# Moving time steps, decays and their spread tiles from VectorE to GpSimd, and splitting four down products with GpSimd's low parts

## What was changed

Of the time steps VectorE keeps the first operations (to `dts`), now at step 24 in place of 31. GpSimd does the rest of the polynomial, the clip, the decays and their high and low parts from its step 25 on, 17 operations a block, and makes the four spread tiles at steps 26 to 29 in place of 32 and 33. The down products of pairs 26 to 29 become three fp32r passes: the weights are split once by GpSimd, ScalarE copies each `prod` to a high part at its step p + 2, and GpSimd subtracts it to get the low part at its step p + 3; `ph` and `pl` have three buffers each. The split products wait for their low part. The weights of the split pairs are stored last, so that they are next to each other.

```diff
-DEPTH = 7
+DEPTH, PARTS = 7, 3
+LOW_BY_VECTOR = []
+LOW_BY_POOL = [26, 27, 28, 29]
+SPLIT = sorted(LOW_BY_VECTOR + LOW_BY_POOL)
...
+        NS = len(SPLIT)
+        ORDER = [p for p in range(1, NP + 1) if p not in SPLIT] + SPLIT
         dn = sb("dn", [P, NP, D])
+        dn_hi, dn_lo = sb("dn_hi", [P, NS, D], F32R), sb("dn_lo", [P, NS, D], F32R)
...
+        ph, pl = sb("ph", [P, PARTS, T], F32R), sb("pl", [P, PARTS, T], F32R)
...
-        WHEN = {"c_parts": [7], "cum": [4], "taps": [2, 3, 3, 4, 4, 5], "xc": [5, 7], "spread": [32, 32, 33, 33], "decay": [6], "stats": [12],
-                "xn": [15], "xl": [16], "dt": [22], "dt_exp": [23], "dt_rest": [31], "route": [22, 23],
+        WHEN = {"c_parts": [7], "cum": [4], "taps": [2, 3, 3, 4, 4, 5], "xc": [5, 7], "spread": [26, 27, 28, 29], "decay": [6], "stats": [12],
+                "xn": [15], "xl": [16], "dt": [22], "dt_exp": [23], "dt_rest": [24], "dt_made": [25], "route": [22, 23],
...
-        dt_step, dt_exp = signal("dt_step_done", 8 + len(LN_ODD)), signal("dt_exp_ready", 1)
+        dt_made = signal("time_steps_made", 2 * len(LN_ODD))
+        dt_step, dt_exp = signal("dt_step_done", 5), signal("dt_exp_ready", 1)
...
+        high_ready = signal("high_part_ready", NS)
+        low_by_vector = signal("low_part_by_vector_ready", max(1, len(LOW_BY_VECTOR)))
+        low_by_pool = signal("low_part_by_pool_ready", max(1, len(LOW_BY_POOL)))
...
         def after_use(eng, b, p):
 
-            if p >= DEPTH:
-                down_done.wait(eng, b, p - DEPTH)
+            q = p - DEPTH if p >= DEPTH else max(q for q in range(1, NQ) if (q - p) % DEPTH == 0)
+            b = b if p >= DEPTH else b - 1
+            if q in SPLIT:
+                wait_low(eng, b, q)
             else:
-                down_done.wait_previous(eng, b, max(q for q in range(NQ) if (q - p) % DEPTH == 0))
+                down_done.wait(eng, b, q)
+
+        def wait_low(eng, b, p):
+
+            if p in LOW_BY_POOL:
+                low_by_pool.wait(eng, b, LOW_BY_POOL.index(p))
+            else:
+                low_by_vector.wait(eng, b, LOW_BY_VECTOR.index(p))
+
+        def after_parts_use(eng, b, k):
+
+            if k >= PARTS:
+                down_done.wait(eng, b, SPLIT[k - PARTS])
+            else:
+                down_done.wait_previous(eng, b, SPLIT[max(m for m in range(NS) if (m - k) % PARTS == 0)])
+
+        def make_low(eng, b, p, done):
+
+            k = SPLIT.index(p)
+            high_ready.wait(eng, b, k)
+            after_parts_use(eng, b, k)
+            eng.tensor_tensor(pl[:, k % PARTS, :], prod[:, p % DEPTH, :], ph[:, k % PARTS, :].bitcast(F32),
+                              ALU.subtract).then_inc(done.sem, 1)
...
+                yield WHEN["dt_made"][0]
+
+                dt_step.wait(pool, b)
+                pool.tensor_tensor(dtq[:, :, :], dts[:, :, :], dts[:, :, :], ALU.mult).then_inc(dt_made.sem, 1)
+                dt_made.wait(pool, b, 0)
+                pool.tensor_scalar(dtl[:, :, :], dtq[:, :, :], 0.25 ** (LN_ODD[0] // 2) / LN_ODD[0],
+                                   0.25 ** (LN_ODD[1] // 2) / LN_ODD[1], ALU.mult, ALU.add).then_inc(dt_made.sem, 1)
+                for n, odd in enumerate(LN_ODD[2:]):
+                    dt_made.wait(pool, b, 1 + 2 * n)
+                    pool.tensor_tensor(dtl[:, :, :], dtl[:, :, :], dtq[:, :, :], ALU.mult).then_inc(dt_made.sem, 1)
+                    dt_made.wait(pool, b, 2 + 2 * n)
+                    pool.tensor_scalar(dtl[:, :, :], dtl[:, :, :], 0.25 ** (odd // 2) / odd, None, ALU.add).then_inc(dt_made.sem, 1)
+                dt_made.wait(pool, b, 2 * len(LN_ODD) - 3)
+                pool.tensor_tensor(dtl[:, :, :], dtl[:, :, :], dts[:, :, :], ALU.mult).then_inc(dt_made.sem, 1)
+                dt_made.wait(pool, b, 2 * len(LN_ODD) - 2)
+                xdt_ready.wait_previous(pool, b)
+                pool.tensor_scalar(dt_[:, :, :], dtl[:, :, :], DT_MIN, DT_MAX, ALU.max, ALU.min).then_inc(dt_made.sem, 1)
+                dt_made.wait(pool, b)
+                filled["cum"].wait_previous(pool, b)
+                if first(b):
+                    pool.wait_ge(s_setup, 3)
+                pool.tensor_tensor(da[:, :, :], dt_[:, :, :], neg_a[:, :].unsqueeze(1).to_broadcast([P, J, H]), ALU.mult)\
+                    .then_inc(da_step.sem, 1)
+                da_step.wait(pool, b, 0)
+                pool.tensor_scalar(da_hi[:, :, :], da[:, :, :], 1.0, None, ALU.mult).then_inc(da_step.sem, 1)
+                pool.tensor_scalar(da_pair[0:HALF_P, :, :], da[0:HALF_P, :, :], 1.0, None, ALU.mult).then_inc(da_step.sem, 1)
+                da_step.wait(pool, b, 2)
+                pool.tensor_tensor(da_pair[HALF_P:P, :, :], da[0:HALF_P, :, :], da_hi[0:HALF_P, :, :].bitcast(F32),
+                                   ALU.subtract).then_inc(da_step.sem, 1)
+                da_step.wait(pool, b, 3)
+                pool.tensor_tensor(da_lo[:, :, :], da[:, :, :], da_hi[:, :, :].bitcast(F32), ALU.subtract).then_inc(da_step.sem, 1)
                 for j in range(J):
                     yield WHEN["spread"][j]
...
                 for p in range(NQ + 1):
                     if p == 3 and b:
                         add_residual(b - 1)
+                    if p - 3 in LOW_BY_POOL:
+                        make_low(pool, b, p - 3, low_by_pool)
                     mixer.advance(p)
                 mixer.advance(LAST)
 
             Mixer(enter(0)).advance(LAST)
+            for i in range(2):
+                pool.wait_ge(s_down[i], 16)
+            pool.tensor_scalar(dn_hi[:, :, :], dn[:, NP - NS:, :], 1.0, None, ALU.mult).then_inc(s_down_parts, 1)
+            pool.wait_ge(s_down_parts, 1)
+            pool.tensor_tensor(dn_lo[:, :, :], dn[:, NP - NS:, :], dn_hi[:, :, :].bitcast(F32), ALU.subtract)\
+                .then_inc(s_down_parts, 1)
             for b in range(NB - 1):
                 experts(b, Mixer(merge(scan(b), enter(b + 1))))
...
+            def high(b, p):
+
+                k = SPLIT.index(p)
+                prod_ready.wait(act, b, p)
+                after_parts_use(act, b, k)
+                act.activation(ph[:, k % PARTS, :], prod[:, p % DEPTH, :], ACT.Copy).then_inc(high_ready.sem, 1)
+
             def gate(b):
 
                 down_done.wait(act, b)
@@ -742,6 +827,8 @@
                 for p in range(begun, NQ):
                     if p:
                         activate(b, p)
+                    if p - 2 in SPLIT:
+                        high(b, p - 2)
...
                     dve.reciprocal(dtr[:, :, :], dtr[:, :, :]).then_inc(dt_step.sem, 1)
                     dt_step.wait(dve, b, 3)
+                    dt_made.wait_previous(dve, b)
                     dve.tensor_tensor(dts[:, :, :], dtr[:, :, :], dtu[:, :, :], ALU.mult).then_inc(dt_step.sem, 1)
-                    dt_step.wait(dve, b, 4)
-                    dve.scalar_tensor_tensor(dtq[:, :, :], dts[:, :, :], 0.25, dts[:, :, :], ALU.mult, ALU.mult)\
-                        .then_inc(dt_step.sem, 1)
-                    dt_step.wait(dve, b, 5)
-                    dve.tensor_scalar(dtl[:, :, :], dtq[:, :, :], 1.0 / LN_ODD[0], None, ALU.mult).then_inc(dt_step.sem, 1)
-                    for n, odd in enumerate(LN_ODD[1:]):
-                        dt_step.wait(dve, b, 6 + n)
-                        dve.scalar_tensor_tensor(dtl[:, :, :], dtl[:, :, :], 1.0 / odd, (dtq if odd > 1 else dts)[:, :, :],
-                                                 ALU.add, ALU.mult).then_inc(dt_step.sem, 1)
-                    dt_step.wait(dve, b, 6 + len(LN_ODD) - 1)
-                    xdt_ready.wait_previous(dve, b)
-                    dve.tensor_scalar(dt_[:, :, :], dtl[:, :, :], DT_MIN, DT_MAX, ALU.max, ALU.min).then_inc(dt_step.sem, 1)
-                    dt_step.wait(dve, b, 6 + len(LN_ODD))
-                    filled["cum"].wait_previous(dve, b)
-                    spread_ready.wait_previous(dve, b)
-                    dve.tensor_tensor(da[:, :, :], dt_[:, :, :], neg_a[:, :].unsqueeze(1).to_broadcast([P, J, H]), ALU.mult)\
-                        .then_inc(da_step.sem, 1)
-                    da_step.wait(dve, b, 0)
-                    dve.tensor_copy(da_hi[:, :, :], da[:, :, :]).then_inc(da_step.sem, 1)
-                    da_step.wait(dve, b, 1)
-                    dve.tensor_tensor(da_lo[:, :, :], da[:, :, :], da_hi[:, :, :].bitcast(F32), ALU.subtract).then_inc(da_step.sem, 1)
-                    dve.tensor_copy(da_pair[0:HALF_P, :, :], da[0:HALF_P, :, :]).then_inc(da_step.sem, 1)
-                    dve.tensor_tensor(da_pair[HALF_P:P, :, :], da[0:HALF_P, :, :], da_hi[0:HALF_P, :, :].bitcast(F32),
-                                      ALU.subtract).then_inc(da_step.sem, 1)
-                    dve.sem_inc(dt_step.sem, 1)
...
+                    dt_made.wait(dve, b)
...
+                if p in SPLIT:
+                    k = SPLIT.index(p)
+                    wait_low(pe, b, p)
+                    if b == 0 and k == 0:
```

(21 more changed lines are left out.)

## The program it belongs to

```python
def reference(x, ...):
    xn = layernorm(x)                                  # x: (8, 512, 128)
    s = ssd(xn)                                        # below
    g = silu(ffn(xn))
    return x + s * g

# ssd: proj = xn @ W_in.T -> z, x_conv, B, C, dt_raw
    xc = silu(causal_conv(x_conv, conv_w))             # 4 taps
    dt = clip(softplus(dt_raw + dt_bias), 1e-4, 0.5)   # time steps, (tokens, 4 heads)
    log_dA = -exp(A_log) * dt                          # decays
    # y: scan over the tokens with states decayed by exp(log_dA)
    y = rmsnorm(y) * silu(z);  return y @ W_out.T

# ffn: top 8 of 64 experts per token, weights cw by sigmoid
    shared = silu(x @ Ws_up) @ Ws_down
    h = silu(einsum('td,edf->etf', x, W_up))           # E 64, F 64
    y = einsum('etf,efd->etd', h, W_down)
    return shared + einsum('etd,te->td', y, cw)
```

## Baseline

| what | before |
|---|---|
| time, median of 3 runs | 571.22 us (571.12 to 571.49) |
| the profiled execution's own time | 571.41 us |
| its span | 569.6 us |
| TensorE busy | 557.2 us, 98% |
| VectorE busy | 381.5 us, 67% |
| GpSimd busy | 315.2 us, 55% |
| ScalarE busy | 304.7 us, 53% |
| TensorE's share of the chain that ended last | 95% |
| down products (L1246), share of that chain | 38% |
| TensorE's granted clock, all 40 slices | 9 (90% or more of full speed) |

### Its profile

One profiled execution on the slowest core, in us unless ns is written; L12 is line 12 of the kernel. 1 busy time (PEld: TensorE's weight loads), 2 busy tenths in 40 slices (PEclk: granted clock), 3 DMA queues, 4 the chain that ended last, 5 costly groups with the idle time before them and its releaser, 6 DMA issues.

```text
span 569.6 us, 8410 instructions
## 1 busy us (share of the span) xinstructions
PE 557.2 (98%) x2402; PEld 384.7 (68%) x2402; DVE 381.5 (67%) x953; ACT 304.7 (53%) x623; POOL 315.2 (55%) x434
## 2 busy tenths in 40 slices
PE   6989999999999999999999999999999999999996
PEld 5857766677566776667756777666766677566763
DVE  3897486865866658766577747677486765865543
ACT  4882465834476363753649237483465734475332
POOL 4268816386183852649434692537817386182950
PEclk9999999999999999999999999999999999999999
DMA  7463325442156323544244432543225532156320
GB/s 254 173 213 142 127 75 193 150 166 108 51 187 214 135 74 106 182 168 165 75 138 148 168 129 75 177 158 139 110 77 191 187 138 83 51 200 203 135 88 18
DMA packets 28893, 79.36 MB, mean 139 GB/s; under 512 B 3120, under 2 KB 9648, under 8 KB 28592
## 3 DMA queue, kind: packets, MB, share of 16 engines
q1 hardware_dynamic: 28128, 78.53, 39.8%
q10 hardware_dynamic: 720, 0.30, 0.2%
HBM read 75.67 MB, written 3.15 MB: 138 GB/s over the span
## 4 chain that ended last, share of the span: by engine, by line
PE 95%; ACT 2%; DVE 2%; issue 1%; POOL 1%; POOLq 0%; DVEq 0%; ACTq 0%
PE bank L1246 38%; PE bank L1077 13%; PE bank L1079 12%; PE bank L1078 12%; PE bank L1187 5%; PE bank L1171 2%; PE bank L1198 2%; PE bank L1155 1%; PE bank L1163 1%; PE bank L1150 1%; PE bank L1140 1%; PE bank L1277 1%; PE bank L1192 1%; PE bank L1142 1%; PE bank L1141 1%
## 5 line engine op out<-in xcount | busy, mean ns | idle before, releaser
L1246 PE MATMUL bank<-prod,dn 128*128 128x512 f32 x512 | 246.8, 592 | 0.0
L1015 DVE TENSOR_TENSOR prod<-bank,cwb 128x512 f32<-128x512 f32 x256 | 172.4, 683 | 86.8 <-ACT bank L729 79.1
L729 ACT ACTIVATE bank<-bank 128x512 f32<-128x512 f32 x264 | 146.8, 580 | 50.1 <-PE bank L1079 48.8
L1077 PE MATMUL bank<-xl,up_hi 128*128 128x512 f32 x264 | 148.2, 561 | 2.2 <-DVE prod L1015 1.8
L1246 PEld LDWEIGHTS bank<-prod,dn 128*128 128x128 f32 x512 | 95.7, 189 | 56.0 <-issue 41.2
L1079 PE MATMUL bank<-xh,up_hi 128*128 128x512 f32 x264 | 104.2, 395 | 0.0
L1078 PE MATMUL bank<-xh,up_lo 128*128 128x512 f32 x264 | 103.6, 393 | 0.0
L532 POOL TENSOR_TENSOR mix<-decay,smask 128x512 f32<-128x512 f32 x32 | 42.2, 1318 | 69.3 <-DVE smask L945 69.1
L521 POOL TENSOR_TENSOR spread_pair<-upper_pair,da_pair 128x256 fp32r<-128x256 f32 x32 | 20.0, 626 | 95.4 <-DVE da_pair L863 95.4
L1077 PEld LDWEIGHTS bank<-xl,up_hi 128*128 128x128 f32 x264 | 50.0, 189 | 28.1 <-issue 16.3
L1078 PEld LDWEIGHTS bank<-xh,up_lo 128*128 128x128 f32 x264 | 50.2, 190 | 21.8 <-issue 20.1
(11 more groups left out here) (154 smaller groups left out, 839.2 us busy)
## 6 DMA issues: line engine op xcount, KB each, us to landing
cwb<-cw_rows SPq DMA_DIRECT2D x127, 512.0 KB, 4.2
x_tok<-x SPq DMA_DIRECT2D x8, 256.0 KB, 2.9
dn<-w_down SPq DMA_DIRECT2D x2, 1024.0 KB, 12.3
x_res<-x_t SPq DMA_DIRECT2D x8, 256.0 KB, 2.6
out<-S SPq DMA_DIRECT2D x8, 256.0 KB, 4.3
landing<-w_up SPq DMA_DIRECT2D x3, 512.0 KB, 10.0
cw_rows<-cws SPq DMA_DIRECT2D x16, 64.0 KB, 2.1
prod<-w_up SPq DMA_DIRECT2D x1, 512.0 KB, 7.8
```

The costliest lines, as they stand in the source:

```text
L729: act.activation(hid[:, :], hid[:, :], ACT.Silu).then_inc(u_read.sem, 1)
L1015: dve.tensor_tensor(prod[:, p % DEPTH, :], u_bank(b, p)[:, :], cwb[:, i % BLOCKS, k % 2, :], ALU.mult)\
L1077: pe.matmul(out_, lhs_hi, rhs_lo, start=start, stop=False)
L1246: pe.matmul(bank[Y_BANK][:, :], dn[:, k, :], prod[:, p % DEPTH, :], start=False, stop=(p == NP))\
```

## Timing with the edit

The kernel now needs 10.4% more time.

The changed kernel takes 630.3 us (630.2 to 631.5) against 571.2 us: 1.104 times as long, 95% interval 1.102 to 1.106. The profiled execution itself took 631.5 us, its span is 629.8 us.

What follows compares the result with a forecast made beforehand. TensorE was taken to bound the kernel, busy 98% of the span. 571.2 + 55 (seven blocks losing 7.9 us each) - 0.7 (last block) = 625.5 us; with 5 us for the clock, 631 us predicted, 613 to 656 in 8 of 10 cases.

Steps and rivals of the forecast that it cites:

- The walk through GpSimd's list: After GpSimd's last gating at 282.65: small operations, spread tiles, low parts in order; last split product ends near 300.5.
- The wait of TensorE: At pair 26, wanted at 288.76, the low part lands at 294.1, so TensorE waits 5.3 us.
- The small operations: GpSimd's 17 time-step and decay operations after its last gating, 0.28 us from start to start, take 4.8 us.
- The clock: TensorE's granted clock may fall from 2.4 GHz in part of each block; 5 us allowed, priced by no row.
- The saving of 0.17 us a product: Split down product 0.69 us against 0.86 us in float32; 5.4 us for 32 products if parts were always ready.
- The strongest case for a gain: Each GpSimd low part lands ahead of its product, leaving only the saving: 565.8 us; chance of faster 0.03.
- VectorE's relief: Some 2.5 us less VectorE work a block, off the chain, since TensorE hardly waits for VectorE.

Runs made afterwards that it cites:

- the move alone: Changed kernel with all down products in float32; time steps, decays and spread tiles stay on GpSimd from step 25 on: 574.2 us, 1.005 times the kernel before.
- the split alone: Kernel before plus split down products of pairs 26 to 29 with GpSimd's low parts; time steps and spread tiles as before: 582.5 us, 1.020 times.

## Review

### Why the prediction was right, and where its steps missed

**The cause.** The changed kernel takes 630.3 us against 571.2 because GpSimd works off its list in order: 17 small time-step and decay operations (5.3 us), three spread tiles (5.3 us), and only then the first low part, for which TensorE stands still 5.3 us in each of the seven blocks that prepare another; a fourth tile and three more low parts follow before the last split product can start. With the four spread tiles put behind the low parts, and nothing else changed, the kernel took 580.3 us: 50.0 of the 59.1 us are the places of the spread tiles. There the 17 small operations stood ahead of the first low part as before, and TensorE did not wait at that product; no run took them out alone. Of the 9.1 us that stayed, 5.9 us are TensorE's wait for the routing weights, whose last operation took VectorE 1.40 us beside a low part on GpSimd, in place of 0.42. Nor does either half of the change cost the 59.1 us by itself: the move alone cost 3.0 us and the split alone 11.3 us, 14.3 us together. What neither does by itself is put the long list ahead of something that TensorE wants.

**The walk through GpSimd's list** was forecast as 4.8 us of small operations, 5.4 us for three tiles, a first low part 1.3 us long, and the last split product done 17.85 us after the last gating. The trace after has 5.3, 5.3 and 1.26 us, and 18.2 us. The wait of TensorE was forecast at 5.3 us and is 5.28 us. A block was forecast to take 7.9 us more and takes 8.2 us more where the clock costs nothing (76.4 against 68.2 us): 7.8 us of it lie behind the routing transposes, where the forecast had put it all, and 0.5 us ahead of them. The small operations are the term that was short, by 0.5 us: their pitch was taken as 0.28 us from operations on one column, and is 0.31 us with 16.

**The clock.** The prediction allowed 5 us for it without a row. The granted clock did fall: in each of the seven blocks it was 0.50, that is 1.2 GHz, behind the wait of 5.3 us, and split passes started 0.43 us apart in place of 0.23. In three blocks it was full again, 2.4 GHz, before the fourth split product, and nothing was lost: the first three ran beside GpSimd's fourth tile and low parts, which set the pace. In the other four the half clock lasted 6.3 to 6.8 us, into the fourth product, and those blocks lost 0.4 to 0.7 us, 2.3 us in all in the profiled execution. With small products filling the wait, five of the seven blocks ran at full clock throughout and took as long as the shortest of the changed kernel, 76.4 us, and the kernel took 632.2 us. The Trainium skill, page "TensorE: Matmul & The Clock Gate", section "HAM oscillation — how this bites in real kernels", holds that gaps of TensorE bring its clock down and that the work behind them then starts at the lower one; the trace agrees, with 0.50 behind the wait. What that costs depended on what ran beside it: with the split alone and its low parts on VectorE, where TensorE waited for nobody behind the wait, 5.0 us at 0.50 cost some 2.4 us.

**The saving of 0.17 us a product** (three passes of 0.23 us against 0.86 us), 0.7 us in the last block and 5.4 us if all parts were ready in time, was never seen. With the split alone the four products took 3.03 us in place of 3.44 us: the first pass of a product behind small ones or behind a wait takes 0.30 to 0.32 us. And the fourth pair waited 0.43 us for its low part. That needs a high part, and this one of three buffers, which comes free when the first product is done: ScalarE's copy for it began 0.1 us after that product's end, both there and in the last block of the changed kernel. That last block took 63.6 us before and after. The strongest case for a gain, every low part ready in time and 565.8 us, was not reached by any run.

**VectorE's relief**, some 2.5 us less work a block, was called free of effect, as it lies off the chain. That step missed something: GpSimd's work on tiles in SBUF makes VectorE's own operations longer, and TensorE waits for some of them. The routing weights' last operation took 0.86 us beside a spread tile, 0.42 us before, and TensorE waited 0.3 us a block for it, 2.1 us in all. The move alone took 574.2 us, with a wait of the same size. The split alone took 582.5 us: beside a low part on GpSimd, VectorE's product of the sigmoids took 1.46 us in place of 0.42, and TensorE then waited 0.9 us a block for VectorE, and 0.5 us more for ScalarE's decays at the head of the next block; with the low parts on VectorE both waits were gone and that stretch of the block was back at its old 54.7 us.

The total came out near the forecast of 631 us, in part by luck, because these misses offset: 0.3 us a block too little, mostly for the wait for the routing weights, 2.7 us too much for the clock, and 0.7 us of saving that did not come.

### What to carry to other kernels

An engine with 45% idle time is not free at a given place: before giving it a result that the busiest engine waits for, add up what stands ahead of that result in its own list, from the last thing that it must wait for itself, and compare with when the result is wanted. Two changes that are each cheap can be dear together, when one lengthens the list in front of the other; here the cure for most of it was to move work that nobody waits for behind work that somebody does. And a slow stretch of the clock has a price only where the slowed engine sets the pace.

### What the runs showed of the hardware

- GpSimd and VectorE lengthen each other's operations on data in SBUF. A VectorE product of two SBUF tiles (128x256) took 1.46 us beside a GpSimd subtraction of two SBUF tiles, 0.42 us otherwise; VectorE's small `tensor_scalar` (128x16) took 1.10 us beside it, otherwise 0.17 us; VectorE's low part took 1.07 us beside GpSimd's spread tiles, 0.68 us without. VectorE's products with one operand in PSUM kept 0.68 us beside the same work. The other way round, single operations of GpSimd's spread tiles took 1.06 us beside VectorE's low parts, 0.61 us otherwise.
- The Trainium skill, page "SBUF — State Buffer", section "Who interferes with whom", says that VectorE with two SBUF inputs and a GpSimd instruction that reads SBUF contend for a shared port, that this port is locked exclusively, and that the order of issue decides which of the two waits. The 1.46 us agree with that (the low part had begun 0.11 us earlier, and the product was longer by 1.04 us, about the rest of it), and so do the unmoved 0.68 us.
- The clock also fell after short waits: with the low parts of the changed kernel on VectorE and waits of 0.30 and 1.18 us ahead of pair 26, the granted clock was 0.57 over the next 4.0 us, though TensorE was busy in all of them. It fell so in five of the seven blocks; these took 71.6 us, and so did the seventh, in which it stayed full. In the run with the spread tiles behind the low parts, whose added waits are at most 0.9 us each, it stayed full.
- 22 products of zeros with 64 rows and 128 columns took 5.2 us and held the clock at 1.00. In two of seven blocks it fell 4 us after them, behind waits of 1.63 and 0.31 us; in the other five it stayed full behind the same waits.
